# The softmax maximum subtracted by a matmul onto the score bank instead of on VectorE

### What is the reference?

```python
scores = jnp.einsum('bihd,bjhd->bhij', qh, qh) / np.float32(np.sqrt(headdim))
attn = jax.nn.softmax(scores, axis=-1)
out = jnp.einsum('bhij,bjhd->bihd', attn, qh).reshape(B * N, k, total)
```

### Which lines change?

The subtraction on VectorE goes. A negative identity in f32 is built once on GpSimd. In each step TensorE, after the transposes and ahead of the products, waits for the maximum and adds minus the maximum, spread over the span, to the score bank. The exponential reads the bank. The next scores in a bank wait for the exponential of two steps earlier rather than for the subtraction.

```diff
-        dif = sb("dif", [128, 2, BH * COLS], F32)
+        neg_ident = sb("neg_ident", [128, 128], F32)
...
+            g.tensor_scalar(neg_ident[:, :], ident[:, :], -1.0, None, ALU.mult).then_inc(S["neg_ready"], 1)
...
             def exponentials(p, t, k):
                 s = STEPS * p + t
-                act.wait_ge(S["d_ready"], s + 1)
+                act.wait_ge(S["shifted"], s + 1)
                 freed(act, s, "a_ready")
-                nc.scalar.activation(ex[0:ROWS, k, :], dif[0:ROWS, k, :], ACT.Exp, scale=HEAD_SCALE)\
+                nc.scalar.activation(ex[0:ROWS, k, :], bank[k][0:ROWS, 0:BH * COLS], ACT.Exp, scale=HEAD_SCALE)\
                     .then_inc(S["e_ready"], 1)
...
             def scores(p, t, k):
                 s, par = STEPS * p + t, p % 2
                 edge = t == 0
-                freed(pe, s, "d_ready")
+                freed(pe, s, "e_ready")
...
+            def shift(p, t, k):
+                s = STEPS * p + t
+                pe.wait_ge(S["mx_done"], s + 1)
+                nc.tensor.matmul(bank[k][:, 0:BH * COLS], neg_ident[0:ROWS, :],
+                                 spread(mx[0:ROWS, k, :], SPAN), start=False, stop=True, skip_group_check=True)\
+                    .then_inc(S["shifted"], 1)
...
             def step(p, t, k):
                 behind(scores, p, t, k)
                 behind(turn, p, t - 2, k)
+                behind(shift, p, t, k)
                 behind(products, p, t - 3, 1 - k)
...
             def score_max(p, t, k):
                 s = STEPS * p + t
                 dve.wait_ge(S["sc_ready"], s + 1)
+                freed(dve, s, "shifted")
                 v.tensor_reduce(heads(mx[0:ROWS, k, :]), score_columns(k), AX.X, ALU.max).then_inc(S["mx_done"], 1)
-
-            def score_dif(p, t, k):
-                s = STEPS * p + t
-                dve.wait_ge(S["mx_done"], s + 1)
-                freed(dve, s, "e_ready")
-                v.tensor_tensor(by_head(dif[0:ROWS, k, :]), score_columns(k),
-                                spread(heads(mx[0:ROWS, k, :]), SPAN), ALU.subtract).then_inc(S["d_ready"], 1)
...
                 behind(output_add, p, t - 4, k)
-                behind(score_dif, p, t, k)
                 behind(output_stats, p, t - 4, k)
                 behind(output_max, p, t - 4, k)
```

More of the change, by code:

```diff
@@ L252, in build @@
             "scales_ready scales_psum chunks_done chunks_h_done chunk_h_in split_done own_psum own_ready cmp_ready act_counted low_ready dve_counted ranked "
-            "folded fold_taken folded_low masked_w zeroed "
+            "folded fold_taken folded_low masked_w neg_ready zeroed "
             "dve_link act_link pool_link "
@@ L259, in build @@
             "cen_done z_psum z_ready unit_psum unit_sb unit_out0 unit_out1 value_in0 value_in1 value_in2 value_in3 "
-            "x_main edge_done x_ready sc_ready mx_done d_ready e_ready sum_done r_ready a_ready aT_psum aT_sb "
+            "x_main edge_done x_ready sc_ready mx_done shifted e_ready sum_done r_ready a_ready aT_psum aT_sb "
             "y_psum ys_done ymax_done "
@@ L1053, in step @@
                 behind(turn, p, t - 2, k)
+                behind(shift, p, t, k)
                 behind(products, p, t - 3, 1 - k)
             pe.wait_ge(S["folded_low"], 2)
+            pe.wait_ge(S["neg_ready"], 1)
             for p in range(len(PASSES)):
@@ L1061, in _ @@
             pe.wait_ge(S["ffn_w"], 16 * 8)
-            pe.wait_ge(S["d_ready"], STEPS * len(PASSES))
+            pe.wait_ge(S["e_ready"], STEPS * len(PASSES))
             pe.wait_ge(S["aT_sb"], STEPS * len(PASSES))
```

### Where does the old version spend its time?

How to read it: one execution, slowest core, us unless ns; L and a number is a source line. 1 busy time by engine, 2 the same in 40 slices (tenths; PEclk the granted TensorE clock), 3 DMA queues, 4 the chain that set the end, 5 groups by cost and what they waited for, 6 DMA issues and landing times.

```text
span 760.8 us, 15611 instructions
## 1 busy us (share of the span) xinstructions
PE 527.6 (69%) x5088; PEld 330.3 (43%) x5088; DVE 629.1 (83%) x1946; ACT 317.4 (42%) x707; POOL 398.8 (52%) x460
## 2 busy tenths in 40 slices
PE   2776702617866757786676788677677697888977
PEld 2532300214433434433344555344565455556755
DVE  7585899608999958999995799999769989999942
ACT  6499720214233433523343443324334334354331
POOL 9301796106444747644464665446547599765200
PEclk9999965857688987788898868979889676886779
DMA  3002602051200151020015213001441530110000
GB/s 74 17 1 45 162 28 55 12 102 37 55 12 12 32 102 30 23 65 13 12 23 106 89 33 83 25 20 30 88 128 44 165 111 25 33 34 28 14 0 28
DMA packets 41511, 37.95 MB, mean 50 GB/s; under 512 B 7521, under 2 KB 35241, under 8 KB 41409
## 3 DMA queue, kind: packets, MB, share of 16 engines
q1 hardware_dynamic: 40588, 36.91, 19.1%
q0 software_dynamic: 848, 0.11, 0.2%
HBM read 21.35 MB, written 7.18 MB: 37 GB/s over the span
## 4 chain that ended last, share of the span: by engine, by line
POOL 30%; issue 26%; DVE 19%; PE 10%; SPq 8%; DMA 3%; ACT 2%; POOLq 0%; DVEq 0%; ACTq 0%
POOL xq L587 15%; POOL at L605 12%; SPq L458 5%; DVE arena L1279 4%; DVE arena L1256 4%; PE bank L884 2%; PE bank L1034 1%; DMA value_scratch<-cen 1%; PE bank L964 1%; DVE dif L1372 1%; PE bank L1024 1%; PE bank L1046 1%; DMA value_scratch<-fT 1%; PE bank L891 1%; DVE rs L1384 1%
## 5 line engine op out<-in xcount | busy, mean ns | idle before, releaser
L605 POOL TENSOR_TENSOR at<-ex,rs 120x336 f32<-120x336 f32 x172 | 130.5, 759 | 219.4 <-DVE rs L1384 219.4
L783 ACT ACTIVATE ex<-dif 120x336 f32<-120x336 f32 x172 | 83.0, 483 | 288.8 <-DVE dif L1372 288.7
L587 POOL TENSOR_TENSOR xq<-arena 128x480 f16<-128x480 f32 x172 | 177.9, 1035 | 41.2 <-PE bank L1024 20.2
L1034 PE MATMUL bank<-ident,at 120*84 120x120 f32 x688 | 125.8, 315 | 78.1 <-POOL at L605 76.8
L1046 PE MATMUL bank<-atT,val 84*32 84x120 f32 (+1 forms) x1376 | 105.2, 315 | 24.1 <-ACT atT L791 20.9
L1366 DVE TENSOR_REDUCE mx<-bank 120x16 f32<-120x336 f32 x172 | 85.4, 497 | 41.2 <-PE bank L1024 40.9
L1034 PEld LDWEIGHTS bank<-ident,at 120*84 120x84 f32 x688 | 77.2, 141 | 96.5 <-POOL at L605 95.3
L1279 DVE TENSOR_SCALAR arena<-iota,ranks 128x512 f16<-128x512 f16 x256 | 116.2, 517 | 0.0
L1377 DVE TENSOR_REDUCE sm<-ex 120x16 f32<-120x336 f32 x172 | 85.0, 494 | 35.3 <-ACT ex L783 35.1
L1024 PE MATMUL bank<-arena,xq 128*128 128x84 f16 x1376 | 99.5, 226 | 9.2 <-POOL xq L587 7.4
L1024 PEld LDWEIGHTS bank<-arena,xq 128*128 128x128 f16 x1376 | 88.1, 112 | 27.5 <-POOL xq L587 10.4
(11 more groups left out here) (193 smaller groups left out, 675.3 us busy)
## 6 DMA issues: line engine op xcount, KB each, us to landing
val<-value_scratch SPq DMA_DIRECT2D x86, 84.0 KB
arena<-arena SPq DMA_DIRECT2D x64, 66.0 KB
arena<-split_scratch SPq DMA_DIRECT2D x8, 512.0 KB, 5.5
val<-value_scratch SPq DMA_DIRECT2D x86, 42.0 KB
value_scratch<-fT SPq DMA_DIRECT2D x12, 256.0 KB, 4.1
value_scratch<-cen SPq DMA_DIRECT2D x12, 256.0 KB, 4.3
arena<-FX SPq DMA_DIRECT2D x32, 64.0 KB, 2.0
arena<-F SPq DMA_DIRECT2D x32, 64.0 KB, 2.3
```

Source lines behind the costliest of these rows:

```text
L587: ins = g.tensor_tensor(out, src, cen, ALU.subtract)
L605: g.tensor_tensor(by_head(at[0:ROWS, k, :]), by_head(ex[0:ROWS, k, :]), spread(heads(rs[0:ROWS, k, :]), SPAN), ALU.mult).then_inc(S["a_rea ...
L783: nc.scalar.activation(ex[0:ROWS, k, :], dif[0:ROWS, k, :], ACT.Exp, scale=HEAD_SCALE)\
L1034: ins = nc.tensor.transpose(bank[2 + k][0:COLS, ROWS * b:ROWS * b + ROWS], at[0:ROWS, k, COLS * b:COLS * b + COLS], ident[0:ROWS, 0:ROWS])
```

### How long did it take before?

| what | value |
| --- | --- |
| time, median of 3 runs | 764.14 us (761.5 to 764.47) |
| profiled execution: its time, its span | 762.62 us, 760.8 us |
| mean granted TensorE clock | 0.823 |
| busy: TensorE matmul, VectorE, ScalarE, GpSimd | 527.6 us (69%), 629.1 us (83%), 317.4 us (42%), 398.8 us (52%) |
| L1366, maximum from PSUM, 172 times | 85.4 us busy, 497 ns each |
| L1372, subtraction, 172 times | 84.5 us busy, 491 ns each |
| L783, exponential, 172 times | 83.0 us busy, 483 ns each |
| L1018, mask matmul of 336 columns, 168 times | 61.6 us busy, 367 ns each |

### What was predicted before the run?

VectorE was taken to set the pace in sorting steps, with a new TensorE loop of about 2.3 us elsewhere. Sum: 764 - 20 (sorting) + 10 (value units) + 3 (other inserts) = 757 us, range 738 to 780.

### Did it help?

Slower: a run takes 2.6% more time than it did.

With the change the kernel took 782.27 us (median of 4 runs, 779.95 to 784.46) against 762.82 us before on the same chip: 1.0256 times as long, 95% interval 1.021 to 1.030. The forecast was 757 us. The profiled execution took 780.88 us, with a span of 779.1 us against 760.8.

A forecast was written before the change was run, and what follows sets the result against it.

The forecast's parts named there:

- The saving: Sorting steps, 16 in each of three passes: VectorE sets the pace, so dropping the 0.41 us subtraction saves 20 us.
- The price: TensorE's new matmul: 0.5 us at full clock, 0.8 at half; loop about 2.3 us, no gain in steps without inserts.
- The value units: 25 steps with value units, no VectorE work to hide TensorE's extra work: lose about 0.4 us each, 10 us.
- The other inserts: Steps with inserts other than sorting work and value units: lose about 3 us.
- The clock: TensorE's granted clock, 0.83 in the sorting stretch against 1.00 with denser work: the added work may well raise it.
- The way to the other side: Clock low a third of the time, loop 4.6 us there, sorting gain cancelled, last pass loses: about 776 us; slower 0.35.

### Why was the prediction wrong?

The main cause of the slowdown: the f32 matmul that does the subtraction takes too long in a step that a loop through TensorE now sets: from one step's maximum by way of this matmul, the products and the next scores to the next maximum. From its start to that of the next matmul work it holds TensorE for 0.76 us. With the same matmul in bf16, in the same place, it held TensorE for 0.25 us and the kernel took 750.4 us in place of 782.3, faster than before the change. The saving that the change was to bring was real: with the subtraction simply left out of the kernel before it took 731.9 us against 764.3. So the f32 matmul and its wait gave back 50 us (782.3 less 731.9; the kernel before took 762.8 us beside the one and 764.3 us beside the other) where 32 had been gained.

The local attention runs in four passes of 43 steps; inserts are pieces of other work in a step, sorting pieces mostly on VectorE and value units on TensorE. The forecast was 7 us faster; the spans say 18.3 us slower. Of the 25 us between them the sorting steps account for 14 (a gain of 5.9 us where 20 were forecast), the steps with few inserts for 5.9 (where nothing was), the value units for about 5 (15.4 in the stretch that holds most of them, where 10 were), the last pass for 7.9 (where nothing was); other inserts and the rest of the span came out about 8 us better than forecast.

- The saving. The prediction held that VectorE's busy time sets a step with sorting work, so that 0.41 us less in each of 48 steps is worth 20 us. This step failed. The 51 steps numbered 7 to 23 in the first three passes, which hold the one-hots, gained 5.9 us: 0.21 us a step in the two passes of the first layer, nothing in the third, which is of the second layer. VectorE's 20.00 of 20 us busy held hidden waiting: the one-hot that meets GpSimd's differences ended 0.15 us after them, whenever it began. In the third pass it began 0.49 us after them before the change and 0.19 us after them with it, so starting earlier only made it longer, 0.99 us in place of 0.69. The chain from VectorE's reciprocal through GpSimd's two operations to that one-hot set the step, and the subtraction was not in it. Shown by two runs: with the subtraction left out and nothing put on TensorE the sorting steps took 3.53 and 3.74 us in the two layers, as with the change; with the change and GpSimd's differences cut to a few columns they fell to 2.80 and 3.11 us. The Trainium skill, page "SBUF — State Buffer", section "Who interferes with whom", states that VectorE and GpSimd share a pair of ports under an exclusive lock, which VectorE's tensor_scalar can need in its fast modes, and that the later one blocks fully. The trace agrees, with that end 0.15 us after GpSimd's.
- The price. The prediction estimated 0.5 us for the matmul at the full clock and 2.3 us for the loop from one maximum to the next, so that steps without inserts stay as they are. The loop was right, the size was not: the matmul measured 0.76 us, the loop 2.57 us against a step of 2.34 us before. The estimate scaled the products by their columns, but one matmul of 336 f32 columns took longer than four of 120 together (0.56 us from start to start). The profile records it as two instructions, 344 for 172 steps, and the bf16 one, a single instruction, held TensorE for a third of the time. The Trainium skill, page "FP8 and Floating Point Precision", section "TensorE Precision Notes", says that true FP32 goes through the array in 4 passes; the trace shows the ratio of about three, not the passes.
- The value units. The prediction let 25 steps with them lose 0.4 us each, 10 us. The steps that hold nothing else lost about 0.9 us each (2.33 to 3.23-3.26 us in the third pass), and the 27 steps numbered 24 to 32 in the first three passes lost 15.4 us in all. The same 0.25 us of the mis-sized matmul is in it; the rest is that the units' own matmuls, about 0.65 us, which had run while VectorE worked, now stood inside the loop.
- The last pass was not in the sum. It lost 7.9 us.
- The other inserts. The prediction let them lose 3 us. Steps 33 to 38 of the first three passes, which hold most of them, gained 3.1 us; why was not looked into.
- The clock. The prediction held that the added work may raise TensorE's clock. It did, from 0.823 to 0.923 in the mean. This did not help enough, since the waits at the lower clock had been cheap before: with the change a step at the lower clock took 4.03 us, 2.57 us at the full one, where several before it had taken 2.33 us at either.
- The way to the other side was named, at 776 us, but for a clock that stays low, with a loop of 4.6 us at it, twice the 2.3 us of the full clock, VectorE's maximum included. The kernel went further, to 782 us, with the clock up; a step at the lower clock took 4.03 us, with the maximum at 0.50 us as before.

Not the order alone: a kernel that kept the subtraction on VectorE and only put the wait for the maximum into TensorE's order took 773.3 us against 764.3, 9 us more. And freeing the order does not repair it: with the f32 matmul issued behind the next scores and ScalarE's copy moved ahead of the exponential the kernel took 781.4 us. The matmul then stands in a second loop, maximum, this matmul, exponential, sum, next maximum, of 2.35 us, and in the steps with value units TensorE is busy 5.85 of 5.97 us. So whether the f32 matmul costs by its place in a loop or as plain work on a TensorE that is nearly full (4.79 of 5.16 us in steps without inserts with the change) is not separated: shortening it helps both. How the 50 us split between the wait and the duration is not settled to a few us either: 9 for the wait alone, 32 between the bf16 and the f32 matmul, and 9 left over for the bf16 matmul itself, if they add up.

### What carries over to other kernels?

Before moving work from a full engine to one with room, write down the loop from a step's result to the same result of the next step, with the moved piece in it, add up beside it what the receiving engine does in a step, and take the moved piece's duration from a row of the same type and width: a few tenths of a microsecond there cost more than the work that was saved elsewhere. A softmax does not change with what is subtracted from all scores of a head's row, so the subtracted maximum does not need f32; in bf16 the same idea was 1.9% faster than the kernel before (1.3% to 2.5%). An engine that is busy all the time can still be waiting: compare the duration of equal instructions in a row, and if one is longer than the others, find what it ends with.

### What did the runs show of the hardware that was not expected?

- An f16 one-hot on VectorE (128 x 512) takes 0.34 us in the sorting steps, but up to 1.13 us where it meets GpSimd's differences of 1.03 us (1.13, 0.99 or 0.69 us as it began 0.05, 0.19 or 0.49 us after them), and then ends 0.15 us after them. The profile counts the wait as busy time of VectorE.
- A matmul of 336 columns against 120 rows holds TensorE, from start to start, for 0.76 us in f32 and 0.25 us in bf16 at the full clock. At the lower clock the f32 one takes 1.42 us (timeline of the kernel after):

```profile
606.74 1.49 PE L1033 MATMUL bank<-mx,neg_ident 120*128 120x336 f32 x2 [2.25 <-DVE mx L1377]
...
608.16 1.07 PE L1054 MATMUL bank<-atT,val 84*64 84x120 f32 x8
```

- Without the subtraction between them, the statistics start 0.37 us after the addition that they read, where the subtraction had followed it by 0.27 us (481.64 to the 481.91 of the subtraction). The statistics wait for a semaphore of that addition, so this is read as a wait of 0.1 us for VectorE's own result that had been covered by the instruction between; no run isolates it. Of the 0.41 us that the subtraction occupied some 0.3 us were thus to be had. Timeline of the kernel before, then of the kernel after:

```profile
481.64 0.34 DVE L1397 TENSOR_TENSOR ys<-bank,z 128x240 f32<-128x240 f32 x1
...
493.63 0.34 DVE L1401 TENSOR_TENSOR ys<-bank,z 128x240 f32<-128x240 f32 x1
494.00 0.47 DVE L1409 BATCH_NORM_STATS2 bst<-ys 128x6 f32<-128x120 f32 x2
```
